# Eight row scatters of the third routing batch change stage: from the end of the attention stage to the start of the expert stage

## The diff under test

The turns of scatters 22 to 29 of the third batch are taken out of the first stage's table. `SOON`, the number of the first scatter that the expert stage issues, goes from 62 to 54, so that the same eight scatters (54 to 61 in the whole count) are issued at the head of GpSimd's list there. No other turn is changed.

```diff
     "scatter21": "- - - - - - - 14645 - - - - - - - -",
-    "scatter22": "- - - - - - - 14777 - - - - - - - -",
-    "scatter23": "- - - - - - - 15019 - - - - - - - -",
-    "scatter24": "- - - - - - - 15151 - - - - - - - -",
...
-    "scatter29": "- - - - - - - 15811 - - - - - - - -",
...
-SOON = 62
+SOON = 54
```

## What the kernel has to compute

```python
def reference(x, adj, ...):
    x = x + _L0_gnn_ref(_layernorm(x), adj, L0_gnn_W, L0_gnn_a)          # first stage
    x = x + _L0_ffn_ref(_layernorm(x), L0_ffn_Wr, L0_ffn_W1s, ...)        # expert stage
    x = x + _L1_gnn_ref(adj, _layernorm(x), L1_gnn_W, ...)                # last stage ...
    x = x + _L1_ffn_ref(_layernorm(x), L1_ffn_router_w, ...)              # ... both in one
    return x

def _L0_ffn_ref(x, Wr, W1s, b1s, W2s, b2s, W1p, b1p, W2p, b2p):
    # 8192 tokens of 128 features, 8 private experts of width 512, the best 2 are used
    shared = gelu(x @ W1s + b1s) @ W2s + b2s
    rw = softmax(x @ Wr)
    topw, topi = top_k(rw, 2)
    topw = topw / sum(topw)
    mask = sum(one_hot(topi, 8) * topw[..., None], axis=-2)
    h = gelu(einsum('bsd,edf->bsef', x, W1p) + b1p)
    priv = einsum('bsef,efd->bsed', h, W2p) + b2p
    return shared + einsum('bsed,bse->bsd', priv, mask)
```

## Baseline

| what | value |
|---|---|
| time, median of 3 runs | 976.03 us (975.63 to 980.17) |
| the profiled execution's own time | 987.0 us |
| its span, first to last instruction | 985.3 us |
| mean granted TensorE clock, as a share of full speed | 0.943 |
| TensorE (PE) busy | 878.6 us, 89% |
| VectorE (DVE) busy | 798.5 us, 81% |
| ScalarE (ACT) busy | 614.0 us, 62% |
| GpSimd (POOL) busy | 385.4 us, 39% |
| the 128 scatters (L380) on GpSimd | 140.5 us busy, 1097 ns each, 63.1 to 276.0 us |

### One profiled run, no edit

One profiled execution on the slowest core, in us unless ns is written; L12 is line 12 of the kernel. 1 busy time (PEld: TensorE's weight loads), 2 busy tenths in 40 slices (PEclk: granted clock), 3 DMA queues, 4 the chain that ended last, 5 costly groups with the idle time before them and its releaser, 6 DMA issues. The chain is left out here.

```text
span 985.3 us, 15056 instructions
## 1 busy us (share of the span) xinstructions
PE 878.6 (89%) x4559; PEld 722.9 (73%) x4559; DVE 798.5 (81%) x2272; ACT 614.0 (62%) x1328; POOL 385.4 (39%) x377
## 2 busy tenths in 40 slices
PE   4888784798979999989999546999999999999997
PEld 3777673676758888778887435888888888888875
DVE  6699974699959877789978258999999999877773
ACT  1887884675647676666676364665666666666533
POOL 2158887678811111267121245564446231000000
PEclk9898996799989999999999757999999999999999
DMA  7477644111424677678775431121212110000000
GB/s 232 161 271 285 230 149 139 38 48 45 163 67 161 237 253 256 236 255 281 254 248 191 147 78 38 31 60 41 57 44 57 33 31 11 12 17 17 11 12 22
DMA packets 68753, 121.16 MB, mean 123 GB/s; under 512 B 9536, under 2 KB 42880, under 8 KB 63680
## 3 DMA queue, kind: packets, MB, share of 16 engines
q1 hardware_dynamic: 54096, 61.12, 18.1%
q0 software_dynamic: 13808, 57.69, 17.8%
q10 hardware_dynamic: 768, 1.38, 0.5%
HBM read 78.74 MB, written 41.42 MB: 122 GB/s over the span
## 5 line engine op out<-in xcount | busy, mean ns | idle before, releaser
L1224 DVE TENSOR_TENSOR r_h_l<-r_hidden,r_h_h 128x512 fp32r<-128x512 f32 x220 | 152.5, 695 | 10.6 <-ACT r_h_h L1164 3.4
L380 POOL DMA_INDIRECT sorted_rows<-rows,index x128 | 140.5, 1097 | 40.2 <-issue 36.3
L1158 ACT ACTIVATE r_hidden<-r_ps_h,r_bias 128x512 f32<-128x512 f32 x156 | 107.3, 689 | 63.1 <-PE r_ps_h L1090 57.7
L1844 ACT ACTIVATE c_hidden_h<-c_ps_u 128x512 fp32r<-128x512 f32 x128 | 76.3, 597 | 79.5 <-PE c_ps_d L1892 64.2
L1502 POOL DMA_INDIRECT c_pick<-routed_rows,slot x96 | 96.6, 1006 | 69.0 <-DVE X L1537 43.0
L1216 DVE CAST r_h_h<-r_hidden 128x512 fp32r<-128x512 f32 x204 | 88.7, 435 | 39.4 <-ACT r_hidden L1158 38.9
L1041 POOL DMA_INDIRECT r_w<-expert_rows,r_fetch x39 | 41.5, 1063 | 176.7 <-PE r_ps_y L1090 169.0
L1514 POOL TENSOR_TENSOR c_rstd<-c_var,nhalf 128x4 f32<-128x4 f32 x30 | 32.9, 1098 | 195.1 <-DVE c_var L1586 194.9
L1719 DVE SCALAR_TENSOR_TENSOR c_hidden_l<-c_ps_u,c_hidden_h 128x512 fp32r<-128x512 f32 x128 | 87.4, 685 | 23.5 <-ACT c_hidden_h L1844 22.7
L1088 PE MATMUL r_ps_h<-r_x_h,r_w 128*128 128x512 f32 x156 | 67.9, 436 | 4.1 <-issue 3.6
L1158 ACT ACTIVATE r_hidden<-r_ps_h,b1s 128x512 f32<-128x512 f32 x64 | 44.1, 690 | 36.5 <-PE r_ps_h L1090 31.3
(11 more groups left out here) (340 smaller groups left out, 2543.9 us busy)
## 6 DMA issues: line engine op xcount, KB each, us to landing
sorted_rows<-a_no_rows SPq DMA_DIRECT2D x16, 624.0 KB, 5.0
r_rows<-sorted_rows SPq DMA_DIRECT2D x39, 256.0 KB, 4.3
routed_rows<-XNT SPq DMA_DIRECT2D x39, 256.0 KB, 4.1
expert_rows<-a_parts SPq DMA_DIRECT2D x16, 512.0 KB, 4.0
a_x_new<-x SPq DMA_DIRECT2D x16, 256.0 KB, 2.9
a_adj<-adj SPq DMA_DIRECT2D x16, 256.0 KB, 3.1
a_raw<-L_ffn_Wp SPq DMA_DIRECT2D x16, 256.0 KB, 3.1
c_adj<-adj SPq DMA_DIRECT2D x16, 256.0 KB, 3.1
```

The lines of the kernel that those rows point to most:

```text
L380: pool.indirect_dma_start(self.sorted, bass.IndirectOffsetOnAxis(ap=self.index[:, k, b:b + 1], axis=0), self.rows[:, b, :], None).then_inc ...
L1158: nc.scalar.activation(hidden[k % NH][:], ps_h[k % NH][:], ACT.Gelu, bias=by).then_inc(gelu_done, 1)
L1224: nc.vector.tensor_tensor(h_l[k][:], hidden[(FC * n + c) % NH][:], h_h[k][:].bitcast(F32), ALU.subtract).then_inc(h_low, 1)
L1844: nc.scalar.activation(hidden_p[k % 2][0][:], ps_u[k % 2][:], ACT.Relu).then_inc(S["hidden_high"], 1)
```

## Expected

GpSimd's scatters were taken to bound the seam before and the private tiles' start: eight more cost 10.6 us, less 3.6 for the earlier start, so 7 us later and 983 us, range 980 to 986.

## Measured

Slower: a run takes 0.66% more time than it did.

| | before | after |
|---|---|---|
| time, median of 20 executions | 978.8 us (970.15 to 987.41) | 984.67 us (978.62 to 989.54) |
| ratio to before, 95% interval | | 1.0066 (1.0042 to 1.0090) |
| the profiled execution's own time | 987.0 us | 983.11 us |
| its span | 985.3 us | 981.3 us |
| mean granted TensorE clock | 0.943 | 0.946 |

The change costs 6.5 us of 979 (4.1 to 8.8). So their spans say nothing of the change, and what follows compares stretches inside them.

What follows compares the result with a forecast made beforehand.

Steps and rivals of the forecast that it cites:

- 7 us more: At the private experts' start: sorted rows come 7 us later (10.6 less 3.6), and the whole 7 us reaches the end.
- GpSimd ends both the first stage and the wait of the private tiles: At the seam and where private experts begin, GpSimd is last: final scatter ends at 170.59 us, sorted rows arrive at 281.06.
- nothing is given back there: Behind the first sorted tile: private tiles keep TensorE full, so the whole 7 us should reach the end.
- out of work: Where private experts begin: TensorE has no work left and stands 6.12 us until the sorted rows arrive at 281.06 us.
- the expert stage begins 3.2 to 4 us sooner: At the seam: without the eight scatters the expert stage begins 3.2 to 4 us sooner; 3.6 was used in the sum.
- TensorE's end, about 167 us, would set this start: At the seam: GpSimd's last work becomes the normalization at 160.42 us, so TensorE's end, about 167, sets the seam.
- the 6.2 us between GpSimd's last scatter and the next stage: At the seam: GpSimd's final scatter ends at 170.59 us; the expert stage's first work starts at 176.75, 6.2 us after.
- its way to no loss at 977 us: At the seam: 6.2 us hang on GpSimd's end, stage begins up to 9.1 us sooner; within 0.5% had chance 0.14.
- the wait grows from 6 to 17 us: Before the first private tile: sorted rows come 7 us later and TensorE's wait grows from 6 to some 17 us.
- the 10.6 us of eight more scatters: In GpSimd's expert-stage list: 74 scatters instead of 66 cost 10.2 to 11.6 us, taken as 10.6.

## Review

### Why the prediction was right in sum and wrong in two of its terms

**The main cause.** The private experts start when all 128 scatters have landed, and GpSimd issues those of the expert stage one after another without a pause. The change puts eight more on that list. With the eight scatters added to the list and nothing else changed, the kernel took 993.5 us against 979 before; with the change made but the eight scatters issued nowhere, it took 968.3 us. The change is the sum of both: the longer list costs 13 to 16 us, the earlier start of the expert stage gives 6 to 10 us back, and the kernel went from 978.8 to 984.7 us, ratio 1.0066 (1.0042 to 1.0090). The prediction had 983 us, 7 us more than the 976 us of the three executions known then, by this mechanism.

**That GpSimd ends both the first stage and the wait of the private tiles: right.** Without the eight scatters the expert stage begins at 167.5 instead of 176.8 us. TensorE then stops 11 us sooner, at 263.9 instead of 275.0 us, and runs into a longer wait: 12.45 instead of 6.12 us in the two profiles. From the first sorted tile to the end the two kernels take the same, 704.2 and 704.9 us, so nothing is given back there, as was forecast. Only "out of work" was too much: the products of the last shared tile, which need no sorted rows, stand behind the wait in TensorE's program.

**That the expert stage begins 3.2 to 4 us sooner: wrong, 8.3 us.** That TensorE's end, about 167 us, would set this start was right. But the 6.2 us between GpSimd's last scatter and the next stage were taken for the barrier, to be paid behind whichever engine is last. They belong to the scatter: in the four profiles in which all 62 scatters stay in the first stage, GpSimd's first instruction of the next stage came 6.17 us behind the end of its last one, and with four of the eight moved it still came 4.0 us behind TensorE's end. With none of the eight there, the next stage came 1.06 us behind TensorE's end, where it had been 9.40 before. (The 9.24 us between the two profiles' starts include 0.90 us by which one execution was ahead anyway.) The prediction had this as its way to no loss at 977 us. The stage did open so, and the loss came all the same.

**That the wait grows from 6 to 17 us: the 10.6 us of eight more scatters were right, the start was not.** Eight steps cost 8 x 1.356 = 10.8 us, and with the early start the first sorted tile comes 276.38 - 265.61 = 10.8 us later with the eight than without. But the wait of 6.12 us was that of an execution of 987.0 us, near the slow end, with a list at 1.45 us a step. With the last eight scatters of the kernel before left out, and with them every wait, the time fell from 979.1 to 977.3 us only, by 4.6 us at most. So a usual execution of the kernel before should wait little: the 12.45 us measured after, less 10.8, leave 1.6 us.

**A term was missing.** In the six profiles in which TensorE waited 5.5 to 13.7 us for the sorted rows, it began behind the wait at 0.50 of its clock, which is 1.2 GHz. The stretch from the first sorted tile to the second, which holds what was left of the shared tiles, took 7.85 to 9.23 us there (9.23 after the change), and 6.40 to 6.42 us in the two runs whose wait was 1.4 us or none, at the upper clock. So the low clock costs 1.4 to 2.8 us of that stretch, which a usual execution before the change should not pay. With the wait partly filled by 40 needless products the kernel took 982.4 us (1.0012 to 1.0080 of before), which does not settle how much of it reaches the end.

**The sum with the measured terms.** Earlier start -8.3, eight steps +10.8, low clock +1.4 to +2.8: 3.9 to 5.3 us, where 6.5 us (4.1 to 8.8) were measured. The prediction's 7 us came near by luck in part: it had 4.7 us too little for the earlier start, which alone would have left about 2 us of loss, and nothing for the low clock, and the two errors went against each other. At its upper end the new sum lies inside the measured interval; the 1 to 3 us that it misses were not traced.

### What to carry to other kernels

Work that is moved across a barrier on the same engine pays only if that engine isn't also what the next stage ends up waiting for: add up its list on the far side first, and charge a wait that appears with the low clock behind it. Here a stage that starts 8 us sooner was worth nothing, as the list had grown by 11. And a wait that one profile shows can belong to that execution: where executions differ by nearly 2%, compare the profiled time with the median before the wait goes into a sum.

### What the runs showed of the hardware that was not expected

- How long a block's end takes depends on what came last: 6.17 us from the end of GpSimd's last scatter to its first instruction in the next block, in four profiles alike (5.85 us behind a scatter of 1.27 us), but 1.06 us behind TensorE's last product. Counted from the start of that scatter the five agree: 7.11 to 7.13 us. The landing of its rows does not fill them: where the private experts begin, the load that waits for all scatters to land was issued 2.3 us behind the start of the last one (273.56 - 271.28). What does was not tried.
- The pitch of GpSimd's scatters differs between executions, even of the same kernel: mean steps of 1.449 and 1.421 us in two profiles of the kernel before, 1.354 to 1.435 us in those of its variants. The shortest step is 0.95 + 0.30 us. What varies is how many scatters are long: 19 or 20 of the list took 1.2 us or more in each of the four profiles with a pitch of 1.40 us or more, 8 to 14 in the four with 1.37 or less. In the profile after, once VectorE had run out of work, the last four took 0.95 to 0.96 us each, while one that was issued within VectorE's comparison of 1.78 us (L1302) took 2.33 us, and one within the reduction of the same length behind it (L1303) 0.96 us:

```profile
224.09 1.78 DVE L1302 TENSOR_TENSOR r_before<-r_tile,ends 128x1560 bf16<-128x1560 f32 x1
224.38 2.33 POOL L372 DMA_INDIRECT sorted_rows<-rows,index  x1 [0.31 <-issue]
225.91 1.78 DVE L1303 TENSOR_REDUCE r_ended<-r_before 128x39 f32<-128x1560 bf16 x1
227.01 0.96 POOL L372 DMA_INDIRECT sorted_rows<-rows,index  x1 [0.30 <-issue]
...
268.76 0.96 POOL L372 DMA_INDIRECT sorted_rows<-rows,index  x1 [0.30 <-issue]
270.02 0.96 POOL L372 DMA_INDIRECT sorted_rows<-rows,index  x1 [0.30 <-issue]
```

  In all eight profiles a scatter issued within this comparison ended 0.83 to 0.84 us behind the comparison's end, whatever its own length (1.41 to 2.48 us). More widely, of the scatters of these expert stages that were issued at least 0.13 us into an operation of VectorE and at least 0.2 us before its end, 70 stood beside one that reads two tiles in SBUF and 21 beside a cast from SBUF to SBUF: each ended 0.82 to 0.88 us behind that operation's end. 41 stood beside one with an operand in PSUM and 8 beside the reduction: each took under 1.0 us. So in this kernel the first two kinds hold a scatter back until they end, and the other two do not.

  The Trainium skill, "DMA: Bandwidth & Descriptors", section "SWDGE vs HWDGE vs iDMA", says that GpSimd writes the descriptors of its DMAs into rings in SBUF, and that VectorE can lock it out of SBUF in some of its modes. These rows agree with that, but they do not show which resource is held, and no run took VectorE's work away.
